# A routed mixture of experts behind gated cross-attention: token rows scattered to a buffer by expert, in place of a table and gathers

## What was changed

Each row of z2 is now written twice by ScalarE, into a ring of six tiles, with two more columns for the token number and the weight. In the attention's steps GpSimd scatters these rows by two indirect DMAs per tile to a buffer that has 2,048 rows for every expert (`padded`), at the row of the rank. The first 320 rows of each expert are filled beforehand by SyncE with zero rows whose token numbers lead to spare output rows. After attention SyncE reads each expert's 320 rows with two plain DMAs; GpSimd takes row numbers and weights from the last two columns. The table, its one-hot products and the gathers are gone. The weights' requests stand earlier in SyncE's order, with a semaphore for w1 and one for w2. All hardware loops over steps and experts are written out.

```diff
-    z2_rows = nc.dram_tensor("z2_rows", [TOKENS, DIM], F32, kind="Internal").ap()
+    padded = nc.dram_tensor("padded", [EXPERTS * TOKENS, ROW], F32, kind="Internal").ap()
+    padded_init = padded.rearrange("(e s) r -> s e r", e=EXPERTS)
...
-        z2 = sb("z2", [P, 2, DIM])
+        z2 = sb("z2", [P, RING, 2, ROW])
...
-            for s in STEPS_BEFORE:
+            for s in range(-2, TILES + 7):
                 step(s, s % 2, s // 2)
...
-            with engine.Fori(FIRST, LAST) as i:
...
@@ SyncE @@
+            sp.wait_ge(empty_ready, 1)
+            for k in range(SLOT_TILES):
+                n = SLOTS[k]
+                sp.dma_start(padded_init[k * P:k * P + n], empty[0:n, k, None, :].to_broadcast([n, EXPERTS, ROW])
+                             ).then_inc(empty_stored, 16)
...
-                t = s - 4
-                if exists(t):
-                    sp.wait_ge(z2_ready, t + 1)
-                    sp.dma_start(z2_rows[bass.ds(t * P, P), :], z2[:, j]).then_inc(z2_stored[j], 16)
...
+            for k in range(2):
+                sp.wait_ge(dispatched[k], 64 * PAIRS // 2)
+
+            def fetch(e):
+
+                if exists(e, EXPERTS):
+                    wait(sp, xg_turned, e - 1)
+                    wait(sp, marked, e - 1)
+                    at = e * TOKENS
+                    sp.dma_start(xg[:, e % 2, 0:2], padded[at:at + 2 * P, :].rearrange("(k p) r -> p k r", p=P)
+                                 ).then_inc(fetched[e % 2], 16)
+                    sp.dma_start(xg[0:SLOTS[2], e % 2, 2], padded[at + 2 * P:at + CAPACITY, :]).then_inc(fetched[e % 2], 16)
...
+                n = e + 3
+                if 2 <= n < EXPERTS:
+                    sp.wait_ge(w2_low, n - 1)
+                    sp.dma_start(raw2[:, n % 2], w2_load[n]).then_inc(w2_loaded[n % 2], 16)
+                n = e + 4
+                if 2 <= n < EXPERTS:
+                    sp.wait_ge(w1_low, n - 1)
+                    sp.dma_start(raw1[:, n % 2], w1_load[n]).then_inc(w1_loaded[n % 2], 16)
+                    fetch(n)
...
@@ GpSimd @@
+            def dispatch(r, k):
+
+                for q in range(2):
+                    pool.indirect_dma_start(padded, bass.IndirectOffsetOnAxis(ap=slot_row[:, r % 2, k, q:q + 1], axis=0),
+                                            z2[:, (2 * r + k) % RING, q], None).then_inc(dispatched[r % 2], 16)
...
-                    pool.tensor_tensor(payload[:, :, :, :], at_c[:, :, None, :].to_broadcast([P, 4, 3, COLS]),
...
-                        done.carry(pool_scratch, minus)
...
+                r = (s - 7) // 2
+                if exists(r, PAIRS):
+                    if j == 1:
+                        mark_tokens(r)
+                        pool.wait_ge(slots_ready, r + 1)
+                        if r == 0:
+                            pool.wait_ge(empty_stored, 16 * SLOT_TILES)
+                    dispatch(r, (j + 1) % 2)
...
-                    for k in range(SLOT_TILES):
-                        at = t * SLOT_TILES + k
-                        pool.indirect_dma_start(xg[0:SLOTS[k], j, k], None, z2_rows,
...
+                    pool.wait_ge(fetched[e % 2], 32 * (e // 2 + 1))
+                    done.mark(pool.tensor_scalar(rows_to[:, e], xg[:, e % 2, :, TOKEN], 0.0, None, ALU.add))
+                    pool.tensor_scalar(slot_w[:, e], xg[:, e % 2, :, WEIGHT], 0.0, None, ALU.add).then_inc(marked, 1)
...
@@ ScalarE @@
+                    act.activation(z2[:, t % RING, :, 0:DIM], x1[:, p, None, :].to_broadcast([P, 2, DIM]), ACT.Identity,
+                                   bias=l2[:, p, 2:3], scale=l2[:, p, 1:2]).then_inc(z2_ready, 1)
...
@@ VectorE @@
+                    dve.scalar_tensor_tensor(slot_row[:, r % 2], ef[:, :, :], float(TOKENS), rank[:, :, :], ALU.mult, ALU.add
+                                             ).then_inc(slots_ready, 1)
...
@@ TensorE @@
-                        for n in range(4):
-                            op = pe.matmul(ps_table, at_p[:, n], payload[:, n].rearrange("p m c -> p (m c)"),
-                                           start=n == 0, stop=n == 3)
-                        op.then_inc(tabled, 1)
```

More of the change, by code:

```diff
@@ L49 @@
 SLOTS = [min(P, CAPACITY - P * j) for j in range(SLOT_TILES)]
-COLS = EXPERTS * SLOT_TILES
+ROW = DIM + 2
+TOKEN, WEIGHT = DIM, DIM + 1
+RING = 6
 DUMMY = SLOT_TILES * P
@@ L66, in done @@
         instruction.then_inc(self.sem, 1)
[L67 removed]
+        self.engine.wait_ge(self.sem, self.k)
     def mark(self, instruction):
@@ L74, in sync @@
     def sync(self):
[L76 to L90, removed]
+        wait(self.engine, self.sem, self.k)
 def exists(t, n=TILES):
-    return not isinstance(t, int) or 0 <= t < n
-def upto(t, n=TILES):
-    return min(t, n) if isinstance(t, int) else t
+    return 0 <= t < n
 def wait(engine, sem, value):
-    if not isinstance(value, int) or value > 0:
+    if value > 0:
         engine.wait_ge(sem, value)
 def build(nc, x, ctx_in, mask, g_xattn, g_ffn, ln_gamma, ln_beta, wq, wkv, wo, bo, gate_w, w1, w2, out):
-    z2_rows = nc.dram_tensor("z2_rows", [TOKENS, DIM], F32, kind="Internal").ap()
+    padded = nc.dram_tensor("padded", [EXPERTS * TOKENS, ROW], F32, kind="Internal").ap()
+    padded_init = padded.rearrange("(e s) r -> s e r", e=EXPERTS)
     x_rows = x.rearrange("b (t p) d -> (b t) p d", p=P)
@@ L193, in build @@
         mv2 = sb("mv2", [P, 2, 2])
-        l2 = sb("l2", [P, 2, 4])
-        z2 = sb("z2", [P, 2, DIM])
-        z2T = sb("z2T", [P, DC, P])
+        l2 = sb("l2", [P, 2, 3])
+        eps_c = sb("eps_c", [P, 1])
+        z2 = sb("z2", [P, RING, 2, ROW])
+        z2T = wq_sb[:, 0, 0:DC * P].rearrange("p (c n) -> p c n", c=DC)
         gexp = sb("gexp", [P, 2, EXPERTS])
@@ L214, in build @@
         rank = sb("rank", [P, 2, 2])
[L215 to L229, removed]
+        slot_row = sb("slot_row", [P, 2, 2, 2], U32)
+        rows_to = sb("rows_to", [P, EXPERTS, SLOT_TILES], U32)
+        slot_w = sb("slot_w", [P, EXPERTS, SLOT_TILES])
         raw1 = sb("raw1", [P, 2, DC, FF])
         raw2 = sb("raw2", [P, 2, FC, DIM])
-        xg = sb("xg", [P, 2, SLOT_TILES, DIM])
-        h_full = sb("h_full", [P, FC, CAPACITY])
+        xg = sb("xg", [P, 2, SLOT_TILES, ROW])
+        h_full = wkv_a[:, 0:FC * CAPACITY].rearrange("p (c s) -> p c s", c=FC)
+        empty = xg[:, 0]
         y = wqT[:, 0:2 * SLOT_TILES].rearrange("p (a t) d -> p a t d", a=2)
@@ L262, in build @@
         ps_count = ps_scores[:, 2, 32:64].rearrange("p (a e) -> p a e", a=2)
-        ps_table = ps_scores[:, 2, 64:64 + 3 * COLS]
         def near_end(e):
-            return isinstance(e, int) and e >= EXPERTS - 2
+            return e >= EXPERTS - 2
         def y_bank(e, k):
@@ L294, in build @@
         x1_stored = [sem(f"x1_stored{k}") for k in range(2)]
[L295 to L298, removed]
+        chosen_ready, counted, counts_read, slots_ready = (sem(n) for n in ("chosen_ready", "counted", "counts_read", "slots_ready"))
+        spare_stored, empty_ready, empty_stored = sem("spare_stored"), sem("empty_ready"), sem("empty_stored")
+        dispatched = [sem(f"dispatched{k}") for k in range(2)]
         dve_done, routing_done, pool_done = sem("dve_done"), sem("routing_done"), sem("pool_done")
-        w_loaded = [sem(f"w_loaded{k}") for k in range(2)]
+        w1_loaded = [sem(f"w1_loaded{k}") for k in range(2)]
+        w2_loaded = [sem(f"w2_loaded{k}") for k in range(2)]
         w1_high, w1_low, w2_high, w2_low = (sem(n) for n in ("w1_high", "w1_low", "w2_high", "w2_low"))
-        gathered = [[sem(f"gathered{p}_{k}") for k in range(SLOT_TILES)] for p in range(2)]
+        fetched = [sem(f"fetched{k}") for k in range(2)]
+        marked = sem("marked")
         added = [sem(f"added{k}") for k in range(2)]
@@ L327, in bank_of, with steps @@
             return BANKS[0][n % 4] if n < N_KEYS else BANKS[1][(n - N_KEYS) % 4]
-        FIRST, LAST = 4, 7
         PAIRS = TILES // 2
-        STEPS_BEFORE = range(-2, 2 * FIRST)
-        STEPS_AFTER = range(2 * LAST, TILES + 7)
+        CONSTS = 8
         block = held.enter_context(nc.Block())
-        def steps(engine, step, *counts, job=None, jobs_after=None):
+        def steps(step, job=None, jobs_after=None):
             jobs_after = jobs_after or JOBS_AFTER
-            for s in STEPS_BEFORE:
+            for s in range(-2, TILES + 7):
                 step(s, s % 2, s // 2)
@@ L344, in steps, with dispatch_done, expert_steps @@
                         job(n, *JOBS[n])
-            with engine.Fori(FIRST, LAST) as i:
[L346 to L367, removed]
+        def dispatch_done(engine, r):
+            engine.wait_ge(dispatched[r % 2], 64 * (r // 2 + 1))
+        def expert_steps(step):
+            for e in range(-4, EXPERTS):
                 step(e, e % 2, e // 2)
@@ L400, in step @@
                     sp.wait_ge(x1_ready, t + 1)
-                    sp.dma_start(out[bass.ds(t * P, P), :], x1[:, p]).then_inc(x1_stored[p], 16)
```

(142 more changed lines are left out.)

102 lines of the change are left out of this document (24 added, 78 removed).

## The computation

```python
x = x + tanh(g_xattn) * xattn(layernorm(x), ctx, ...)      # softmax over 64 masked keys, 16 heads
x = x + tanh(g_ffn) * ffn(layernorm(x), gate_w, w1, w2)
# ffn:
probs = sigmoid(xf @ gate_w.T)
top_vals, sel = top_k(probs, 2)
weights = top_vals / (top_vals.sum(-1, keepdims=True) + 1e-06)
ranks = ...   # running count of each expert over the tokens, minus 1
valid = ranks < capacity                                    # 320
slot = where(valid, flat_sel * capacity + ranks, sentinel)
padded = zeros(...).at[slot].set(x_rep).reshape(E, capacity, d)
h = gelu(einsum('ecd,edf->ecf', padded, w1))
out_padded = einsum('ecf,efd->ecd', h, w2)
out = (where(valid, out_padded[slot], 0) * weights).reshape(T, 2, d).sum(1)
```

## The kernel as it stood

| what | value |
|---|---|
| median of three | 385.99 us |
| profiled execution, its span | 380.34 us, 378.6 us |
| TensorE, VectorE, ScalarE, GpSimd busy | 83%, 64%, 53%, 64% of the span |
| TensorE's last product ends | about 355 us |
| last indirect write to the output begins | 370.06 us |
| gather of a block (L547), 48 of them | 1,025 ns each on GpSimd |
| adding write of a block (L559), 48 of them | 1,693 ns each on GpSimd |
| payload of the table (L481), 100 to 180 us | 1,153 ns each on GpSimd |

### One profiled run, no edit

How to read it: one execution, slowest core, us unless ns; L and a number is a source line. 1 busy time by engine, 2 the same in 40 slices (tenths; PEclk the granted TensorE clock), 3 DMA queues, 4 the chain that set the end, 5 groups by cost and what they waited for, 6 DMA issues and landing times.

```text
span 378.6 us, 7049 instructions
## 1 busy us (share of the span) xinstructions
PE 313.5 (83%) x2123; PEld 273.9 (72%) x2123; DVE 241.3 (64%) x616; ACT 199.8 (53%) x569; POOL 242.1 (64%) x306
## 2 busy tenths in 40 slices
PE   8989797999999999978401999999999999989500
PEld 3467575888889898867300999999998888889400
DVE  0679775468999898988870476666655555565000
ACT  1466676587876768673410466655555555553200
POOL 6325439755758585655345458888887878886562
PEclk9999989899999999999755799999999999999955
DMA  6993000011011000001116247788876676753332
GB/s 202 229 355 124 0 3 28 16 37 36 28 34 38 28 28 28 28 30 56 43 24 211 62 155 187 196 201 185 189 180 153 167 165 150 169 115 48 42 43 27
DMA packets 31504, 38.23 MB, mean 101 GB/s; under 512 B 4132, under 2 KB 25272, under 8 KB 31480
## 3 DMA queue, kind: packets, MB, share of 16 engines
q1 hardware_dynamic: 23504, 27.43, 22.5%
q0 software_dynamic: 7936, 10.49, 17.1%
q10 hardware_dynamic: 40, 0.02, 0.0%
HBM read 28.10 MB, written 9.83 MB: 100 GB/s over the span
## 4 chain that ended last, share of the span: by engine, by line
POOL 14%; PE 14%; DMA 13%; issue 7%; DVE 2%; ACT 1%; POOLq 0%; ACTq 0%; DVEq 0%
DMA out_dram<-wqT,rows_to 11%; POOL out_dram L559 10%; PE ps_scores L1237 6%; PE ps_out L1253 4%; POOL xg L547 3%; PE ps_misc L1253 2%; DMA xg<-z_rows,rows_from 2%; PE ps_pT L1221 1%; POOL payload L481 0%; PE ps_scores L1155 0%; DVE value_t L987 0%; ACT value_t L676 0%; DVE top_i L890 0%; DVE gden L955 0%; PE ps_scores L1182 0%
## 5 line engine op out<-in xcount | busy, mean ns | idle before, releaser
L559 POOL DMA_INDIRECT out_dram<-wqT,rows_to x48 | 81.3, 1693 | 23.8 <-issue 11.0
L1237 PE MATMUL ps_scores<-value_t,score_t 128*128 128x320 f32 x384 | 61.3, 316 | 5.9 <-DVE value_t L987 5.8
L547 POOL DMA_INDIRECT xg<-z_rows,rows_from x48 | 49.2, 1025 | 23.9 <-issue 13.4
L1237 PEld LDWEIGHTS ps_scores<-value_t,score_t 128*128 128x128 f32 x384 | 57.8, 192 | 7.6 <-DVE value_t L987 4.8
L1135 PE MATMUL ps_scores<-score_t,xn 128*128 128x512 f32 x192 | 56.2, 436 | 0.0
L1169 PE MATMUL ps_out<-value_t,pT 128*128 128x256 f32 (+1 forms) x384 | 52.1, 286 | 0.4 <-DVE x L864 0.3
L994 DVE TENSOR_TENSOR score_t<-raw,score_t 128x1024 fp32r<-128x1024 f32 x16 | 19.6, 1225 | 50.0 <-ACT score_t L683 50.0
L1169 PEld LDWEIGHTS ps_out<-value_t,pT 128*128 128x128 f32 x384 | 46.9, 189 | 1.2 <-DVE x L864 0.9
L1253 PE MATMUL ps_out<-score_t,value_t 128*128 128x256 f32 x336 | 43.9, 287 | 0.0
L508 POOL TENSOR_TENSOR probs<-probs,norm 128x1024 f32<-128x1024 f32 x16 | 30.5, 1904 | 20.1 <-DVE norm L909 13.5
L1135 PEld LDWEIGHTS ps_scores<-score_t,xn 128*128 128x128 f32 x192 | 37.6, 196 | 7.1
(11 more groups left out here) (180 smaller groups left out, 617.7 us busy)
## 6 DMA issues: line engine op xcount, KB each, us to landing
raw<-in_L_ffn_w_dram SPq DMA_DIRECT2D x32, 512.0 KB, 5.0
out_dram<-x SPq DMA_DIRECT2D x16, 128.0 KB, 1.7
z_rows<-z SPq DMA_DIRECT2D x16, 128.0 KB, 1.7
wq_sb<-in_L_xattn_Wq_dram SPq DMA_DIRECT2D x1, 1024.0 KB, 7.9
wo_sb<-in_L_xattn_Wo_dram SPq DMA_DIRECT2D x1, 1024.0 KB, 6.8
x_all<-in_x_dram SPq DMA_DIRECT2D x1, 1024.0 KB, 10.0
x_all<-in_x_dram SPq DMA_DIRECT2D x1, 768.0 KB, 12.3
xg<-z_rows,rows_from POOLq DMA_INDIRECT x48, 3.5
```

The source lines that it names most:

```text
L547: pool.indirect_dma_start(xg[0:SLOTS[k], j, k], None, z2_rows, bass.IndirectOffsetOnAxis(ap=rows_from[0:SLOTS[k], at:at + 1], axis=0)).the ...
L559: pool.indirect_dma_start(out, bass.IndirectOffsetOnAxis(ap=rows_to[0:SLOTS[k], at:at + 1], axis=0), y[0:SLOTS[k], j, k], None, compute_op ...
L1237: op = pe.matmul(ps_scores[:, f, 0:CAPACITY], w1_hl(p, a)[:, c, f * P:(f + 1) * P], x_hl(p, b)[:, c], start=c == 0 and (a, b) == PARTS[0], ...
```

## On the chip

The edit saved 3.8% of the run time.

The kernel after takes 369.45 us (median of four runs, 368.29 to 370.64); the kernel before, run beside it, took 384.95 us (median of four, 381.10 to 387.54). The medians differ by 15.5 us. The ratio of the fast runs alone is 0.9622, 95% interval 0.9571 to 0.9673: faster; without the one run of before that lies over 1.5% above its fastest, 387.54 us, before's median is 383.91 us and the gain 14.5 us.

A forecast was written before the change was run, and what follows sets the result against it. The prediction took TensorE and VectorE as busiest in attention and the accumulating writes, every 9.93 us, as limiting the experts. Gains of 16 us (experts and end), 3 (between stages) and 1 (attention) off 386 gave 366 us, range 355 to 382.

The forecast's parts named there:

- the chain of landings: Experts: an expert's adding writes start only when the previous expert's have landed, recurring every 9.93 us against 8.65 for products.
- The experts and the end: From the experts' first product to the program's end: TensorE paces the experts, end at 362 instead of 378.6, gaining 16 us.
- TensorE's part: Experts: 16 experts at 8.65 us each, 138 us from the first product at 208.6.
- The end: After the experts' products: about 15 us for the last writes and the end.
- Attention: Attention: VectorE sheds some ten small operations per tile pair, GpSimd swaps its payload for two scatters per step; 1 us gained.
- GpSimd's idle 27 us of 80: Attention: this idle time should hold two scatters per step, 2 to 3.4 us plus issue.
- The strongest rival: Attention: scatters ahead of GpSimd's split and normalisation delay TensorE, half of 64 us exposed, about 398 us; slower: chance 0.10.
- Between attention's last product and the experts' first: Between the stages: scatters, their landing and one plain read replace table, conversion and gathers; about 3 us less.
- The milder rival: Experts: weight traffic, not gathers, slows landings; writes keep a period near 9.4 us, about 376 us results; no separate chance given.

## Review

### Why the prediction was right, and where its terms were off

The forecast was 366 us, range 355 to 382; the kernel takes 369.45 us against 384.95 before, ratio 0.9622 (0.9571 to 0.9673).

**The main cause.** Before, GpSimd had six indirect DMAs for every expert, three gathers and three adding writes, which recurred every 9.93 us, while TensorE needs 8.66 us for an expert's products. With the gathers of twelve experts left out of the kernel before (its loops written out), and nothing of routing, weights or adding writes changed, it took 368.18 us, ratio 0.9664 (0.9594 to 0.9734): within the intervals, as much as the whole change gives. With gathers put back on GpSimd in the kernel after, it took 398.99 us and an expert 11.2 us, 1.3 us of them for row numbers and weights that GpSimd did not have to read in the kernel before. The Trainium skill, page "DMA: Bandwidth & Descriptors", section "SWDGE vs HWDGE vs iDMA", says that a plain transfer belongs on SyncE or ScalarE and that accumulation is tied to GpSimd. The trace agrees on the plain part: a gather held GpSimd for 1,025 ns on the mean, and each of SyncE's two plain requests for an expert took SyncE 0.36 to 0.83 us, most of them under 0.5.

**Which part of GpSimd's work held the experts.** The prediction put it on the chain of landings: the next expert's writes start only when the last ones have landed, and a landing takes 5.85 us with gathers behind it on the queue. That reading was incomplete, as GpSimd's timeline of one expert in the kernel before shows (L559 the adding writes, L547 the gathers):

```profile
285.86 1.62 POOL L559 DMA_INDIRECT out_dram<-wqT,rows_to  x1 [0.47 <-DMA out_dram<-wqT,rows_to]
287.79 1.58 POOL L559 DMA_INDIRECT out_dram<-wqT,rows_to  x1 [0.31 <-issue]
289.67 1.95 POOL L559 DMA_INDIRECT out_dram<-wqT,rows_to  x1 [0.30 <-issue]
291.93 1.02 POOL L547 DMA_INDIRECT xg<-z_rows,rows_from  x1 [0.30 <-issue]
293.25 0.98 POOL L547 DMA_INDIRECT xg<-z_rows,rows_from  x1 [0.30 <-issue]
294.54 0.90 POOL L547 DMA_INDIRECT xg<-z_rows,rows_from  x1 [0.31 <-issue]
295.79 1.63 POOL L559 DMA_INDIRECT out_dram<-wqT,rows_to  x1 [0.34 <-DMA out_dram<-wqT,rows_to]
```

The gathers were issued in that very wait, and GpSimd was occupied nearly to its end, until 295.44 us where the next write began at 295.79: from 270 to 340 us its writes waited for a landing for only 2.4 us in all. With 3.7 us of arithmetic on GpSimd ahead of each expert's writes in the kernel after, where SyncE reads the rows, the kernel took 390.67 us, with an expert every 10.6 us on the mean and no wait for a landing. So GpSimd's time is enough by itself. The landings did get shorter without the gathers: in the kernel before without those of twelve experts, the first write of the next expert began 3.82 us after the last one's start (6.12 us before, 289.67 to 295.79). Whether landings of 5.85 us alone, on an idle GpSimd, would also hold the experts was not tried; by the rows above they would, at an estimate of 3.8 us from the first write's start to the last's, 5.85 us and 0.3 us of restart, about 10 us. The two limits lay nearly on top of each other, and the gathers made both.

**The experts and the end, forecast to gain 16 us, gained 10.2.** TensorE's part was nearly right: 139.8 us from the first product to the last against 138 in the sum, 146.4 before. The end was undersized: about 15 us forecast, 20.0 measured. Near the end TensorE makes the last expert's result soon after the one before, and stands at 348.5 us; the last three sets of adding writes still follow each other at 338.65, 347.00 and 354.48 us, so nearly two sets are left when TensorE stops. From the end of the last write's issue to the end of the program it is also 8.9 us (359.6 to 368.5), against 7.1 before (371.5 to 378.6). The traces of the kernels measured here fall in two groups: 7.0 to 7.2 us in the four whose GpSimd gathers rows, with loops written out or gathers put back too, and 8.8 to 8.9 us in the four whose SyncE reads them; why stays open.

**Attention.** The step that GpSimd's idle 27 us of 80 would hold the scatters was right: a scatter took 1,032 ns, GpSimd rose to 64.05 us of 80, and attention became 1.6 us shorter (1 forecast); which of the removed operations gave it was not tried. The strongest rival, scatters that delay the next tile's split and normalisation on GpSimd (about 398 us), did not come about.

**Between attention's last product and the experts' first**, 2.8 us were gained, with 3 forecast.

**The milder rival**, that the weights' traffic slows the landings, falls: the kernel before without the gathers of twelve experts moved the same weights, and its landings were short and TensorE without a gap from 220 to 340 us.

**Loops and weights.** The kernel before with nothing but its loops written out took 382.76 us, ratio 1.000 (0.9956 to 1.0044). The prediction gave neither loops nor the order of the weights a term. The second was right only with the reads well placed: the kernel after with w1 before w2, two experts ahead, and the reads four experts ahead took 381.13 us, as a read that waits until GpSimd has read its tile stood in front of the next w1 on SyncE; with the reads three experts ahead it took 366.20 us. So the weights' earlier place brings no time of its own that shows, but it keeps the move of the reads to SyncE from costing about 12 us.

### What to carry to other kernels

Add up the time an engine spends on issuing, in order, for one unit of work, and compare it with the unit's time on TensorE, before putting a wait down to the landing that ends it; here 9.93 against 8.66 us named the limit. It did not give the gain: 16 experts at that difference would be 20 us, and the experts and the end gave 10.2, as TensorE ran ahead of the writes without a gap up to 280 us. When transfers move to another engine's queue, look at what will stand behind a waiting one: the same reads, asked for one expert further ahead in front of the weights, took away about two thirds of the gain (ratio to before 0.9863 against 0.9614). And size the end by the slowest chain that is left, not by one set of writes.

### What the runs showed that was not expected

An indirect DMA held GpSimd for 1,032 ns when it scatters 128 rows, and for 1,025 ns when it gathers and 1,740 ns when it adds a block of an expert, of 128, 128 and 64 rows (means of the kernel after, before and after): here an adding write took about two thirds more.

The start of the program varied. In the profiled execution of the kernel after, the first transposes waited for the load of gate_in until 5.12 us (3.77 before), and the products that follow took 2.07 us for a pair where they took 1.12 before, at a granted clock of 1.00 from 4 to 18 us in both. The stretch to the first score product was 4.5 us longer by it. Three kernels with the same code up to the experts reached that product between 33.9 and 35.6 us, so the code alone does not cost it; what slowed those products is open. The profiled execution took 370.22 us and the other three runs 368.29 to 370.64 us, so they may hold part of it too, and the change may be worth a few us more than was measured.
